# Conditional residual kernel: y and x1 kept with channels on partitions, turned by VectorE in 32x32 blocks

## The edit

x, W, affine_w and the result are loaded and stored in another arrangement: partition 32a + r holds token (or row) 32n + r of the channels of quarter a, in runs of 128 channels (512 bytes), with one transfer for each quarter of the partitions. VectorE's 32x32 block transpose of such a tile gives channels on partitions and tokens along the row. So W is turned by VectorE, x is turned by VectorE into xt (in SBUF), and ScalarE copies it into xt_ps, where V h is added as before. x1 is copied out of xt_ps by ScalarE (x1t). The main product has W stationary and xm_hi or xm_lo moving, 512 tokens, so y has channels on partitions; d and the bias are then per partition, and ScalarE applies both as it leaves y_ps. GpSimd clips and adds x1t; VectorE turns the sum into z_blocks, which is stored. The second rank product, the broadcasts of d and bias, the DRAM copy of d and the second load of x for batches 0 and 1 are gone; h of these two is computed in later steps. The chunks of W_dec have 480 columns (510 before).

```diff
-        x_v = x.rearrange("b (p t) c -> b p t c", p=P)
-        out_v = out.rearrange("b (p t) c -> b p t c", p=P)
+        x_v = x.rearrange("b (n r) (a k) -> b a r n k", r=Q, a=QUADS)
+        out_v = out.rearrange("b (n r) (a k) -> b a r n k", r=Q, a=QUADS)
+        w_v = weight.rearrange("(n r) (a k) -> a r n k", r=Q, a=QUADS)
...
+            def load_x(b):
+                for a in range(QUADS):
+                    eng.dma_start(x_blocks[b % 2][quads[a], :, :], x_v[b][a]).then_inc(x_loaded[b % 2], 16)
...
@@ scalar
+            def copy_xt(b, c0):
...
+                eng.activation(xt_ps[:, c0:c0 + 2, :], xt[b % 2][:, c0:c0 + 2, :], ACT.Identity).then_inc(xt_copied, 2)
...
+            def split_x1(b, c0):
...
+                eng.activation(x1t[b % 2][:, c0:c0 + 2, :], xt_ps[:, c0:c0 + 2, :], ACT.Identity).then_inc(x1_kept, 2)
+                for c in range(c0, c0 + 2):
+                    eng.activation(xm_hi[b % 2][:, c, :], xt_ps[:, c, :], ACT.Identity,
+                                   scale=s_tab[:, c, b:b + 1]).then_inc(xm_hi_done, 1)
+            def scale_y(b, t):
...
+                if n >= 1:
+                    eng.wait_ge(z_turned, NT * (n - 1) + t + 1)
+                eng.wait_ge(y_done, NT * n + t + 1)
+                eng.activation(y[:, t, :], y_ps[t % 2][:, :], ACT.Identity, bias=cols[:, CT + t:CT + t + 1],
+                               scale=d_tab[:, t, b:b + 1]).then_inc(y_scaled, 1)
...
@@ vector
-            def make_x1(b, t):
...
-                eng.tensor_tensor(x1[half][:, t, :], rank_ps[t % 2][:, :], x_in[half][:, t, :], ALU.add)\
...
-                eng.tensor_tensor(y[:, t, :], y_ps[t % 2][:, :], d_all[half][:, :], ALU.mult)\
...
+            def turn_x(b, c):
...
+                eng.transpose(to[:, c, :].rearrange("p (n r) -> p n r", r=Q), x_blocks[b % 2][:, :, c * Q:(c + 1) * Q])\
+                    .then_inc(xt_turned, 1)
...
+            def turn_z(b, t):
...
+                eng.transpose(z_blocks[b % 2][:, :, t * Q:(t + 1) * Q], y[:, t, :].rearrange("p (n r) -> p n r", r=Q))\
+                    .then_inc(z_turned, 1)
...
@@ gpsimd
-                eng.tensor_tensor(y[:, t, :], y[:, t, :], bias_all[:, :], ALU.add).then_inc(biased, 1)
...
+                eng.tensor_scalar(y[:, t, :], y[:, t, :], CLAMP, -CLAMP, ALU.min, ALU.max).then_inc(clipped, 1)
...
+                eng.tensor_tensor(y[:, t, :], y[:, t, :], x1t[b % 2][:, t, :], ALU.add).then_inc(z_ready, 1)
...
@@ tensor
-            def rank_tile(b, t):
...
-                eng.matmul(rank_ps[t % 2][:, :], h_stack[0:RANKS, t * P:(t + 1) * P], v_stat[0:RANKS, :], start=True,
-                           stop=True).then_inc(rank_done, 1)
...
-                    eng.matmul(bank, xm_hi[half][:, c, toks], w_hi[:, c, :], start=c == 0, stop=False)
...
+                    eng.matmul(bank[:, cols], w_hi[:, c, out_cols], xm_hi[b % 2][:, c, cols], start=c == 0, stop=False)
```

More of the change, by code:

```diff
@@ L38, in build @@
     GAIN = 1.0 / MU ** 0.5
-    TILE_COLS = P * K
     CHUNKS = 8
-    CHUNK = (P // CHUNKS + 1) * K
-    CHUNK_ENDS = [min(q * CHUNK, TILE_COLS) for q in range(CHUNKS + 1)]
+    CHUNK = P // CHUNKS * K
     DEC_BUFS = 3
@@ L46, in build @@
     U_BANKS = -(-K // KB)
[L47 to L53, removed]
     EARLY = 2
-    LATE_FIRST = 3
-    VA_RANKS = (slice(0, RANKS), slice(RANKS, 4 * GR))
-    LATE = [(b, t) for b in range(EARLY) for t in range(NT)]
+    LATE = [(e, t) for e in range(EARLY) for t in range(NT)]
+    STACK_STEPS = [EARLY + e * (NT + 1) for e in range(EARLY)]
+    TILE_STEPS = [STACK_STEPS[e] + 1 + t for e, t in LATE]
+    HALVES = (slice(0, S // 2), slice(S // 2, S))
+    END_OPS = 3
     ctx = ExitStack()
@@ L229, in _ @@
-            eng.dma_start(weight_rows[:, :, :], weight.rearrange("(t p) c -> p t c", p=P))\
-                .then_inc(weight_loaded, 16)
-            eng.dma_start(first_x[:, :, :], x_v[0]).then_inc(x_loaded[0], 16)
+            for a in range(QUADS):
+                eng.dma_start(affine_rows[quads[a], :, :], affine_v[a]).then_inc(affine_loaded, 16)
+            for a in range(QUADS):
+                eng.dma_start(w_blocks[quads[a], :, :], w_v[a]).then_inc(weight_loaded, 16)
+            eng.wait_ge(affine_loaded, 16 * QUADS)
@@ L232, in _ @@
+            load_x(0)
             for q in range(CHUNKS):
-                if q == 5:
-                    eng.dma_start(x_in[1][:, :, :], x_v[1]).then_inc(x_loaded[1], 16)
                 load_dec(q)
[L236 to L244, removed]
@@ L256, in _ @@
[L256 to L264, removed]
+                if q == 2:
+                    load_x(1)
+            for b in range(EARLY, EARLY + 4):
+                eng.wait_ge(xt_turned, CT * (b - 1))
+                load_x(b)
@@ new lines, in store, with store_late, step @@
+            def store(b):
+                eng.wait_ge(z_turned, NT * (b - EARLY + 1))
+                for a in range(QUADS):
+                    eng.dma_start(out_v[b][a], z_blocks[b % 2][quads[a], :, :]).then_inc(out_stored[b % 2], 16)
+            def store_late(e):
+                eng.wait_ge(late_z_turned, NT * (e + 1))
+                for a in range(QUADS):
+                    eng.dma_start(out_v[e][a], late_z[quads[a], :, :]).then_inc(late_stored, 16)
+            def step(b, last=False):
+                if b + 4 < B:
+                    eng.wait_ge(xt_turned, CT * (b + 3))
+                    load_x(b + 4)
+                if b > EARLY:
+                    store(b - 1)
+                for e in range(EARLY):
+                    if b - 2 == TILE_STEPS[NT * e + NT - 1]:
+                        store_late(e)
+                if last:
+                    for n in range(2):
+                        part = slice(n * TB // 2, (n + 1) * TB // 2)
+                        eng.wait_ge(end_step, END_OPS * (n + 2))
+                        for a in range(QUADS):
+                            eng.dma_start(out_v[b][a][:, part, :], z_blocks[b % 2][quads[a], part, :])\
+                                .then_inc(out_stored[b % 2], 16)
@@ L404, in _ @@
+            keep_w(1)
+            square_w(0)
+            keep_w(2)
+            square_w(1)
+            keep_w(3)
+            for c in range(2, CT):
+                square_w(c)
             for c in range(CT):
                 split_early_x(0, c)
-            eng.wait_ge(setup_dve, 7)
-            eng.activation(inv[:, :], var[:, :], ACT.Sqrt).then_inc(setup_act, 1)
+            eng.wait_ge(norm_step, 1)
+            eng.activation(inv[:, :, :], var[:, :, :], ACT.Sqrt).then_inc(root_ready, 1)
@@ L420, in _ @@
-            last.then_inc(setup_act, 1)
+                for e in range(EARLY):
+                    ranks = slice(e * GR, (e + 1) * GR)
+                    last = eng.activation(vt_hi[:, c, ranks], r_ps[:, c * P + e * GR:c * P + (e + 1) * GR],
+                                          ACT.Identity, scale=s_tab[:, c, e:e + 1])
+            last.then_inc(vt_hi_done, 1)
+            keep_early_y(0, 1)
+            keep_early_y(0, 2)
             keep_rows(2)
-            keep_first_y(1)
+            for c in range(CT):
+                split_early_x(1, c)
@@ L423, in _ @@
+            keep_early_y(0, 3)
             keep_rows(3)
-            keep_first_y(2)
+            eng.wait_ge(va_done, 1)
+            for e in range(EARLY):
+                for g in range(3):
+                    last = eng.activation(va_stat[e][g * GR:(g + 1) * GR, :], h_ps[e * GR:(e + 1) * GR, :],
+                                          ACT.Identity)
+                last.then_inc(va_hi_done, 1)
             keep_rows(4)
-            keep_first_y(3)
-            for c in range(CT):
-                keep_xt(1, range(c, c + 1))
-                split_early_x(1, c)
@@ L441, in _ @@
[L441 to L456 removed]
+            copy_xt(EARLY, 0)
@@ new lines, in _ @@
+            keep_early_y(1, 3)
+            copy_xt(EARLY, 2)
+            stack_h(EARLY)
+            for c0 in range(0, CT, 2):
+                split_x1(EARLY, c0)
+            stack_h(EARLY + 1)
+            def step(b, last=False):
+                if not last:
+                    for c0 in range(0, CT, 2):
+                        copy_xt(b + 1, c0)
+                if b > EARLY:
+                    scale_y(b - 1, 3)
+                scale_y(b, 0)
+                if not last:
+                    split_x1(b + 1, 0)
+                    scale_y(b, 1)
+                    split_x1(b + 1, 2)
+                    if stack_in(b) is not None:
+                        e = stack_in(b)
+                        stack(e, r_ps, late_stack[e], late_h_done, late_hi_done, late_copied, e)
+                    scale_y(b, 2)
+                    if b + 2 < B:
+                        stack_h(b + 2)
+                    return
+                scale_y(b, 1)
+                scale_y(b, 2)
+                eng.wait_ge(z_turned, NT * (b - EARLY))
+                for m, toks in enumerate(HALVES):
+                    eng.wait_ge(half_done, m + 1)
```

(218 more changed lines are left out.)

844 lines of the change are left out of this document (322 added, 522 removed).

## The computation

```python
U = (mu @ W_dec + b_dec).reshape(B, IN_DIM + 1, K)
param = einsum('bik,kj->bij', U, V)
x = x + einsum('bsd,bde->bse', x, param[:, :-1, :]) + param[:, -1, :][:, None, :]

styles = w @ (affine_w * gain).T + affine_b
dcoefs = rsqrt(sum((weight[None] * styles[:, None, :]) ** 2, axis=2) + 1e-08)
y = einsum('blc,oc->blo', x * styles[:, None, :], weight) * dcoefs[:, None, :]
x = x + clip(y + bias, -256, 256)
```

## The kernel as it stood

| | before |
|---|---|
| median of 3 runs | 312.53 us |
| the profiled execution | 312.65 us |
| its span | 310.9 us |
| TensorE (PE) busy | 294.6 us, 95% |
| VectorE (DVE) busy | 213.0 us, 69% |
| GpSimd (POOL) busy | 167.7 us, 54% |
| ScalarE (ACT) busy | 124.4 us, 40% |
| chain that ended last | PE 75%, DMA 10%, DVE 8% |
| DMA moved | 58.52 MB in 19660 packets |

### One profiled run, no edit

The page is one execution under the profiler, slowest core; times in us unless marked ns, Lnnn a source line. Parts: engine busy times, 40 slices in busy tenths (PEclk is TensorE's granted clock), DMA queues, the critical chain, the costliest instruction groups (busy, mean ns, idle before and its releaser), DMA issues.

```text
span 310.9 us, 4981 instructions
## 1 busy us (share of the span) xinstructions
PE 294.6 (95%) x1931; PEld 228.2 (73%) x1931; DVE 213.0 (69%) x361; ACT 124.4 (40%) x243; POOL 167.7 (54%) x141
## 2 busy tenths in 40 slices
PE   3699999999999999999999999999999999999991
PEld 2675456597778787878887787878787778878881
DVE  0325202077768697988787878889796958686796
ACT  3565416256352433343535344252424243535300
POOL 4000000379655656675848576666758585747540
PEclk9999999999999999999999999999999999999997
DMA  6999999991152715334351917061433744433033
GB/s 159 340 381 390 385 401 384 395 365 42 28 122 95 270 36 173 133 130 149 111 187 43 375 58 272 34 235 71 156 148 138 284 148 171 158 138 152 2 157 114
DMA packets 19660, 58.52 MB, mean 188 GB/s; under 512 B 2536, under 2 KB 11836, under 8 KB 15668
## 3 DMA queue, kind: packets, MB, share of 16 engines
q1 hardware_dynamic: 18640, 57.86, 52.0%
q10 hardware_dynamic: 996, 0.34, 0.7%
HBM read 40.99 MB, written 16.81 MB: 186 GB/s over the span
## 4 chain that ended last, share of the span: by engine, by line
PE 75%; DMA 10%; DVE 8%; issue 2%; POOL 2%; SPq 1%; ACT 0%; DVEq 0%; POOLq 0%
PE y_ps L884 14%; PE y_ps L886 13%; PE y_ps L885 13%; PE xt_ps L808 9%; DMA dec<-in_L_cond_W_dec_dram 5%; PE h_ps L827 4%; PE y_ps L768 3%; PE xt_ps L836 3%; DMA x_in<-in_L_cond_weight_dram 3%; DMA x_in<-in_x_dram 3%; DVE xm_lo L493 2%; PE r_ps L849 2%; PE h_ps L849 2%; DVE y L520 2%; PE xt_ps L884 1%
## 5 line engine op out<-in xcount | busy, mean ns | idle before, releaser
L708 POOL TENSOR_TENSOR x<-x,y 128x512 f32<-128x512 f32 x52 | 67.7, 1305 | 53.5 <-DVE y L526 53.5
L884 PE MATMUL y_ps<-w_hi,xm_hi 128*128 128x512 f32 x224 | 91.3, 408 | 0.4 <-DVE xm_lo L493 0.4
L886 PE MATMUL y_ps<-w_hi,xm_lo 128*128 128x512 f32 x224 | 88.5, 395 | 0.0
L885 PE MATMUL y_ps<-w_lo,xm_hi 128*128 128x512 f32 x224 | 88.4, 395 | 0.0
L701 POOL TENSOR_TENSOR y<-y,bias_all 128x512 f32<-128x512 f32 x52 | 68.1, 1314 | 20.5 <-DVE y L520 20.5
L526 DVE TENSOR_SCALAR y<-y 128x512 f32<-128x512 f32 x52 | 43.1, 835 | 28.1 <-POOL y L701 28.0
L355 ACT ACTIVATE xt<-xt_ps 128x512 f32<-128x512 f32 x60 | 31.7, 604 | 73.1 <-PE xt_ps L808 73.1
L493 DVE SCALAR_TENSOR_TENSOR xm_lo<-xt_ps,tab_all,xm_hi 128x512 fp32r<-128x512 f32 x64 | 43.8, 744 | 20.4 <-ACT xm_hi L372 19.1
L884 PEld LDWEIGHTS y_ps<-w_hi,xm_hi 128*128 128x128 f32 x224 | 42.1, 188 | 12.4 <-issue 2.8
L886 PEld LDWEIGHTS y_ps<-w_hi,xm_lo 128*128 128x128 f32 x224 | 42.0, 188 | 10.3
L885 PEld LDWEIGHTS y_ps<-w_lo,xm_hi 128*128 128x128 f32 x224 | 42.2, 189 | 8.9
(11 more groups left out here) (131 smaller groups left out, 306.1 us busy)
## 6 DMA issues: line engine op xcount, KB each, us to landing
x_in<-in_x_dram SPq DMA_DIRECT2D x15, 1024.0 KB, 7.3
dec<-in_L_cond_W_dec_dram SPq DMA_DIRECT2D x14, 1020.0 KB, 14.8
out_dram<-x SPq DMA_DIRECT2D x13, 1024.0 KB, 4.8
d_all<-d_dram SPq DMA_DIRECT2D x16, 256.0 KB, 3.2
dec<-in_L_cond_W_dec_dram SPq DMA_DIRECT2D x2, 540.0 KB, 12.5
x_in<-in_L_cond_weight_dram SPq DMA_DIRECT2D x1, 1024.0 KB, 8.8
x<-in_x_dram SPq DMA_DIRECT2D x1, 1024.0 KB, 12.2
dec<-in_x_dram SPq DMA_DIRECT2D x1, 1024.0 KB, 6.5
```

The lines of the kernel that those rows point to most:

```text
L708: eng.tensor_tensor(x1[half][:, t, :], x1[half][:, t, :], y[:, t, :], ALU.add).then_inc(out_ready, 1)
L884: eng.matmul(bank, xm_hi[half][:, c, toks], w_hi[:, c, :], start=c == 0, stop=False)
L885: eng.matmul(bank, xm_hi[half][:, c, toks], w_lo[:, c, :], start=False, stop=False)
L886: last = eng.matmul(bank, xm_lo[half][:, c, toks], w_hi[:, c, :], start=False, stop=c == CT - 1)
```

## Forecast, written ahead of the run

The prediction took TensorE to bound the main steps. From 312.5 us it took 37 for fourteen steps and 2 for the start, added 3 for stalls and 1 for the end: 277.5, stated as 277 us, range 269 to 290.

## Timing with the edit

The edit saved 6.2% of the run time.

The kernel after takes 293.24 us (median of 4 runs, 292.31 to 294.16) against 312.63 us before; the ratio is 0.9377, with a 95% interval of 0.934 to 0.9414. It is faster by 19.4 us, and 16 us slower than forecast. The profiled execution has a span of 292.1 us (310.9 before).

The account below looks back on a forecast made before the run.

Parts of the forecast that it names:

- The size of a step: Fourteen main steps: TensorE sets the time; 16.49 us falls to 13.8 with late work, about 13.3 without.
- The neighbours: Other engines per main step, under TensorE's 13.8 us: VectorE 12.7 us, GpSimd 11.5, ScalarE some 12.
- The strongest way to a slower kernel: Main steps: block transposes at 1.28 us, VectorE 17.4 us a step, kernel near 325 us; chance of slower 0.06.
- The allowance for stalls: Whole run: engines close behind TensorE, tied by single buffers; 2 to 3 us added, 3 in the sum.
- The step that failed: Start: loses four sets of turns (W, three of x) but mostly waits for w_dec; 2 us less.
- the store at the end: End of kernel: chain of small operations, now with a transpose and stores in 512-byte runs; 1 us more.

Follow-up runs that it names:

- run 32: Not a label of a run: the words are part of "TensorE had run 32 products of only 16 columns", from 19.7 to 24.2 us.

## Looking back

### Why the prediction was right in its direction and wrong in its size

**The main cause of what was measured.** The change takes work from TensorE in every step, and a step fell from 16.5 to 14.15 us on average, 28.3 us over twelve steps. Against that the start, up to the end of the first product tile of batch 2, became 12.6 us longer, mainly because W and x are now loaded by transfers that land in only 32 partitions each. Between 5 and 15 us, with these in flight, the DMA moved 227 GB/s (312 in the old kernel), and w_dec behind them came late: its last product began at 67.7 us and not at 61.0. With four transfers per load as well, and the same runs of 512 bytes, but each over all 128 partitions, the kernel took 285.3 us and not 293.2. By the traces that first tile was then done with at 85.6 us and not at 94.4, which is 8.8 of the 12.6 us. (These transfers leave the data in another arrangement, so that kernel gives a time and not the reference's result.)

**The size of a step was right.** The forecast was 16.49 less 1.75 for the turns of x and 0.96 for the second rank product, 13.8 us with late work and 13.3 without it. Ordinary steps measured 13.85 to 13.89 with it and 13.17 without. TensorE stayed the bound in them: in the step from 137.92 to 151.81 us its products waited for nothing.

**The neighbours were priced well enough.** A block transpose was priced as a plain pass, 0.69 us, and measured 0.68. The strongest way to a slower kernel, transposes at 1.28 us, didn't come. The Trainium skill's page "Vector Engine (DVE) Microarchitecture Reference", section 3.8 on the reshape front-end, says that the transposing array is pipelined to sustain one element per cycle and lane; the trace agrees, since a transpose took no longer than another pass over the same tile (0.68 and 0.69 us). Clips on GpSimd were overpriced (1.28 for 0.61 us).

**The allowance for stalls was somewhat small.** 3 us were set aside over the whole run. Twelve steps at 2.71 us less each would have given 32.5 us, and they gave 28.3, so 4.2 were missing in them. Two steps also make h for a late batch, 1.0 us of TensorE's time that had stood in the start and that the forecast put into no step; they took 14.9 and 14.4 us. And VectorE waited for the store of batch 0 before it could write the same buffer for batch 1; the step in which that wait fell took 15.2 us. With a second buffer alone the kernel took 290.2 us, so that wait cost some 2.5.

**The step that failed is the start.** It was forecast 2 us shorter, as TensorE loses its turns of W and x there and "mostly waits for w_dec". It became 12.6 us longer, a miss of 14.6 out of 16.2 us; the steps, the stalls and the end together missed the other 1.6. The sentence held its own refutation: if the start waits for a load, then what matters is what the change does to the loads, and this change puts four transfers of 32 partitions where one of 128 stood. The diff shows it, and only the store at the end was charged for it, with 1 us for the wrong property, the runs of 512 bytes. Given these loads alone, with everything else as before, the old kernel went from 312.3 to 323.4 us. With the new kernel's loads in runs of 8 KB, still four transfers of 32 partitions, it took 294.0 us: run length wasn't the cause.

The rule that bears on this is in the Trainium skill's page "SBUF — State Buffer", section "Door 1: The DMA port swizzle": the bandwidth depends on how many of the 16 ports the partitions reach, and partitions 0 to 31 reach 8. The traces agree, with 227 GB/s over 32 partitions and 328 over 128 in the same stretch, w_dec partly mixed in; which ports were used no run shows. The rule had not been applied in the forecast.

**Two smaller parts of the late start.** The forecast took 73.00 us as the beginning of the steps in the old kernel; that was the last tile of batch 1, and batch 2 began at 77.8 (89.5 after). That tile had a purpose: it ran beside the chain from h to the rank product of batch 2. The change runs it ahead of h, and nothing is left beside the chain. With the tile put back there alone the kernel took 290.8 us, 2.5 less. And TensorE's granted clock fell: it was busy 4.75 of the 10 us from 60 to 70, at 0.67 of full on average, and after that wait its next products lay 0.43 us apart, not 0.24, until 73.7 us, the lower of its two levels (1.2 GHz) for the higher (2.4). From that spacing, and from the last product of w_dec (1.83 us, and 1.01 with the fast loads), an estimate of the cost is 2 to 3 us. It is part of the 8.8, since with the fast loads the clock was full from 60 to 70 us; there it fell later, to 0.50 from 76 to 82 us.

The clock also fell earlier, within 20 to 30 us, in every profile of a kernel with the change and not in the old one. A stretch of the new kernel (the third figure from the end is the granted clock, 0.57 of full), then of the old one (1.00):

```profile
25.00:30.00 5.00, 5.00 (x23) 2.43 (x16) 2.11 (x6) 1.33 (x3) 0.00 (x0) 0.57 1.05 383
```
```profile
25.00:30.00 5.00, 5.00 (x32) 3.07 (x32) 2.95 (x8) 2.07 (x5) 0.00 (x0) 1.00 1.04 388
```

From 19.7 to 24.2 us TensorE had run 32 products of only 16 columns; the first sixteen products of w_dec behind them took 3.4 us, and the next sixteen 1.75. The fall stands with the fast loads too (0.70 in the same five us), so it is no part of the 8.8 us; what it costs at the end was not tested.

What stays is argued, not tested: between the rank products of batches 2 and 3 (86.3 to 95.3 us) ScalarE works without a pause from 87.1 to 95.2 us, two copies of x1, four splits, the stack of h and two copies of x, and TensorE only one tile beside it.

### What to carry to other kernels

A change that reshapes a tile also reshapes its transfers. For each load in a stretch that waits for memory, ask how many partitions one transfer lands in, before asking how long its runs are; where blocks of 32 partitions need data of their own, start such loads where nothing urgent queues behind them.

When a step is shortened at its bound, look at what the removed or moved work used to cover: a tile that seems to be just next in line may be the one that hides a chain.

### What the runs showed of the hardware that had not been expected

- Loads of 256 KB that land in 32 partitions keep the DMA engines busy (share 1.03 to 1.19) and yet move 226 or 227 GB/s in 5 to 15 us, with runs of 8 KB as with 512 bytes. Over 128 partitions, with runs of 512 bytes 64 KB apart, it was 328, and 312 in the kernel before, with runs of 2 KB (W) and 8 KB (x).
- The loss is larger than the loads themselves, as what queues behind them waits too: W and four x of 1 MB each, in that form and in runs of 512 bytes, cost the kernel before 11 us.
- On GpSimd a clip with two constants over 128x512 took 0.61 us, an addition of two tiles of that size 1.30.
